# A decoder layer on one core: the first table of expert blocks is built from 20 tiles, turned on VectorE, and the handover to the experts is reordered

## The diff under test

The early table's blocks are counted from 20 tiles (steps 24 to 27), its columns are put in `early_f`, turned by one DVE transpose of 32x32 blocks into `early_row` and copied to `block_tab`, all in steps up to 27. PE's two matmuls and DVE's copy in step 30 are gone. ACT copies the first two transposed blocks before its one-element Gelu. In `expert_act` the read of block c+6 comes last. In steps 31 and later `route_dve_bank` comes ahead of `statistics` on DVE. On POOL `ratio_pool(B + 2)` comes behind `expert_pool(5)` and no longer behind `expert_pool(7)`.

```diff
-EARLY, EARLY_TILES = 30, 22
+EARLY, EARLY_TILES = 30, 20
...
+        early_f = sb("early_f", [P, 2, BLK])
+        early_row = sb("early_row", [P, 2, BLK])
+        unread = sb("unread", [P, 1])
...
-                if not own and isinstance(h, int) and c == B - 2:
-                    nc.tensor.wait_ge(s_qk, 2 * B)
-                    table_pe(0)
...
                     add_result(h, c)
+                    route_dve_bank(h, c)
                     statistics(h, c)
                     yield
-                    route_dve_bank(h, c)
                     route_dve(h, c)
...
         def early_table(c):
             V = nc.vector
-            if c == EARLY_TILES + 3:
+            if c == EARLY_TILES + 4:
                 V.wait_ge(s_begun, EARLY_TILES // 2)
                 blocks_of(cv(C_REGION, E), 0)
-            if c == EARLY_TILES + 4:
+            if c == EARLY_TILES + 5:
                 ends_of_blocks()
-            if c == EARLY_TILES + 5:
                 step_of_table(V.tensor_scalar(skip[:, :], nblocks[:, :], -float(P), float(CAP), ALU.mult, ALU.add))
+            if c == EARLY_TILES + 6:
                 passed_blocks()
-            if c == EARLY_TILES + 6:
-                step_of_table(V.tensor_scalar(block_f[:, 0:1], ...))
-                V.scalar_tensor_tensor(out=block_f[:, 1:2], ...).then_inc(s_block, 1)
-            if c == B - 2:
-                table_to_row(0, 0, EARLY)
+                step_of_table(V.tensor_scalar(early_f[:, 0, 0:1], ...))
+                step_of_table(V.scalar_tensor_tensor(out=early_f[:, 1, 0:1], ...))
+            if c == EARLY_TILES + 7:
+                step_of_table(V.transpose(early_row[0:BLK, :, :]..., early_f[0:BLK, :, :]...))
+                V.tensor_copy(block_tab[0:1, :, 0:EARLY], early_row[0:1, :, 0:EARLY]).then_inc(s_tab, 1)
+                V.wait_ge(s_tab, 1)
...
         def expert_act(h, c, _):
             n = U * h + c
-            if isinstance(h, int) and c + LEAD == EARLY:
-                (waits for the late table, all sent rows, pads)
-            if c >= 0 and block_there(h, c, LEAD):
-                read_rows(h, c, LEAD)
             if block_there(h, c, 0):
                 (Gelu of block n)
             if block_there(h, c, 2):
                 (copy of gotT)
+            if isinstance(h, int) and c + LEAD == EARLY:
+                (the same waits)
+            if c >= 0 and block_there(h, c, LEAD):
+                read_rows(h, c, LEAD)
...
-            nc.scalar.activation(hidden[0:1, 0, 0:1], eps[0:1, 0:1], ACT.Gelu)
             act.wait_ge(s_tab, 1)
-            for c in (-2, -1, 0):
-                expert_act(0, c, None)
+            expert_act(0, -2, None)
+            expert_act(0, -1, None)
+            nc.scalar.activation(unread[0:1, :], eps[0:1, 0:1], ACT.Gelu)
+            expert_act(0, 0, None)
...
-            for c in (5, 6, 7):
+            expert_pool(0, 5, None)
+            ratio_pool(B + 2)
+            for c in (6, 7, 8):
                 expert_pool(0, c, None)
-            ratio_pool(B + 2)
-            expert_pool(0, 8, None)
             expert_pool(0, 9, None)
...
+            nc.vector.memset(early_f[:, :, :], 0.0)
```

More of the change, by code:

```diff
@@ L33 @@
 U = 8
-EARLY, EARLY_TILES = 30, 22
-assert EARLY <= (EARLY_TILES * P * TOPK - E * (P - 1)) // P and EARLY_TILES % 2 == 0
+EARLY, EARLY_TILES = 30, 20
+assert EARLY <= (EARLY_TILES * P * TOPK - E * (P - 1)) // P and EARLY <= BLK and EARLY_TILES % 2 == 0
 C_IDENT = 0
@@ L196, in build @@
         block_f = sb("block_f", [P, 2])
+        early_f = sb("early_f", [P, 2, BLK])
+        early_row = sb("early_row", [P, 2, BLK])
+        unread = sb("unread", [P, 1])
         block_tab = sb("block_tab", [P, 2, BLOCKS], I32)
-        p_blocks = [p_qk[:, 2 * P:4 * P], p_v_bank[:, 0:2 * P]]
+        p_block = p_v_bank[:, 0:2 * P]
         got = sb("got", [P, U, ROW])
@@ L1034, in passed_blocks @@
             step_of_table(V.tensor_reduce(block_sum[:, :], past[:, :, :], AX.X, ALU.add))
[L1036 to L1041, removed]
         def early_table(c):
             V = nc.vector
-            if c == EARLY_TILES + 3:
+            if c == EARLY_TILES + 4:
                 V.wait_ge(s_begun, EARLY_TILES // 2)
                 blocks_of(cv(C_REGION, E), 0)
-            if c == EARLY_TILES + 4:
+            if c == EARLY_TILES + 5:
                 ends_of_blocks()
-            if c == EARLY_TILES + 5:
                 step_of_table(V.tensor_scalar(skip[:, :], nblocks[:, :], -float(P), float(CAP), ALU.mult, ALU.add))
+            if c == EARLY_TILES + 6:
                 passed_blocks()
-            if c == EARLY_TILES + 6:
-                step_of_table(V.tensor_scalar(block_f[:, 0:1], block_sum[:, 0:1], float(E - 1), float(F), ALU.min, ALU.mult))
-                V.scalar_tensor_tensor(out=block_f[:, 1:2], in0=number, scalar=float(P), in1=block_sum[:, 1:2], op0=ALU.mult, op1=ALU.add).then_inc(s_block, 1)
-            if c == B - 2:
-                table_to_row(0, 0, EARLY)
+                step_of_table(V.tensor_scalar(early_f[:, 0, 0:1], block_sum[:, 0:1], float(E - 1), float(F), ALU.min, ALU.mult))
+                step_of_table(V.scalar_tensor_tensor(out=early_f[:, 1, 0:1], in0=number, scalar=float(P), in1=block_sum[:, 1:2], op0=ALU.mult, op1=ALU.add))
+            if c == EARLY_TILES + 7:
+                step_of_table(V.transpose(early_row[0:BLK, :, :].rearrange("p w b -> p (w b)"), early_f[0:BLK, :, :].rearrange("p w b -> p (w b)")))
+                V.tensor_copy(block_tab[0:1, :, 0:EARLY], early_row[0:1, :, 0:EARLY]).then_inc(s_tab, 1)
+                V.wait_ge(s_tab, 1)
         def left_by_early():
@@ L1083, in late_table, with table_pe @@
             V.tensor_scalar(block_f[:, 1:2], block_sum[:, 1:2], late_row[:, 0:1], float(E * CAP), ALU.add, ALU.min).then_inc(s_block, 1)
-        def table_pe(late):
-            nc.tensor.wait_ge(s_block, late + 1)
+        def table_pe():
+            nc.tensor.wait_ge(s_block, 1)
             for which in range(2):
-                mm = nc.tensor.matmul(p_blocks[late][0:1, which * P:(which + 1) * P], block_f[:, which:which + 1], ident, start=True, stop=True)
+                mm = nc.tensor.matmul(p_block[0:1, which * P:(which + 1) * P], block_f[:, which:which + 1], ident, start=True, stop=True)
             mm.then_inc(s_blockT, 1)
@@ L1170, in expert_act @@
                 nc.scalar.copy(gotT[:, c % 2, :], p_gotT[c % 2]).then_inc(s_gT, 1)
+            if isinstance(h, int) and c + LEAD == EARLY:
+                nc.scalar.wait_ge(s_tab, 2)
+                for t in range(4):
+                    nc.scalar.wait_ge(s_sent[t], 16 * TOPK * B // 4)
+                nc.scalar.wait_ge(s_padsent, 16 * (E + 1))
+            if c >= 0 and block_there(h, c, LEAD):
+                read_rows(h, c, LEAD)
         def expert_dve(h, c, cols):
@@ L1236, in _ @@
                 expert_pe(0, c, None)
-            table_pe(1)
+            table_pe()
             expert_steps(pe, expert_pe, 12)
@@ L1360, in _ @@
             expert_dve(0, 11, cols)
-            table_to_row(1, EARLY, BLOCKS - EARLY)
+            dve.wait_ge(s_blockT, 1)
+            nc.vector.tensor_copy(block_tab[0:1, :, EARLY:], p_block[0:1, :].rearrange("p (w b) -> p w b", w=2)[:, :, 0:BLOCKS - EARLY]).then_inc(s_tab, 1)
+            dve.wait_ge(s_tab, 2)
             expert_steps(dve, expert_dve, 12)
```

## What the kernel has to compute

```python
x = x + self_attention(layernorm(x))           # 16 heads of 8, rotary, causal, window 32
x = x + cross_attention(layernorm(x), ctx)     # 16 heads, causal window 16, biases
x = x + ffn(layernorm(x))
# ffn: 8 experts, 2 per token
probs = softmax(x @ gate_w); topw, topi = top_k(probs, 2); topw /= topw.sum()
out[token] = sum over its 2 experts of topw * (gelu(x @ w1[e]) @ w2[e])
```

## Baseline

| | us |
|---|---|
| median of 3 runs | 556.38 (555.62 to 557.83) |
| time of the profiled execution | 551.89 |
| its span | 550.0 |
| PE busy | 478.8 (87%) |
| DVE busy | 378.4 (69%) |
| ACT busy | 332.3 (60%) |
| POOL busy | 309.5 (56%) |

### Profiler output for the unedited kernel

One profiled execution on the slowest core, in us unless ns is written; L12 is line 12 of the kernel. 1 busy time (PEld: TensorE's weight loads), 2 busy tenths in 40 slices (PEclk: granted clock), 3 DMA queues, 4 the chain that ended last, 5 costly groups with the idle time before them and its releaser, 6 DMA issues.

```text
span 550.0 us, 30504 instructions
## 1 busy us (share of the span) xinstructions
PE 478.8 (87%) x11889; PEld 397.1 (72%) x11889; DVE 378.4 (69%) x1330; ACT 332.3 (60%) x981; POOL 309.5 (56%) x417
## 2 busy tenths in 40 slices
PE   2589999999998898899999999887869999999920
PEld 2366777777776676677777777666869999999920
DVE  5467888888886454767977778865766666666626
ACT  3466777778777685778888887774323344334400
POOL 2444545454446352567778787764766555555524
PEclk9999999999999998989999999998989999999985
DMA  9211111111111000011101111112224222222139
GB/s 236 85 58 47 53 57 49 48 57 57 48 49 44 14 18 9 28 33 34 44 29 39 34 38 41 32 34 60 68 69 113 70 70 72 64 60 69 50 136 333
DMA packets 40806, 35.02 MB, mean 64 GB/s; under 512 B 6413, under 2 KB 37263, under 8 KB 40736
## 3 DMA queue, kind: packets, MB, share of 16 engines
q1 hardware_dynamic: 26192, 20.29, 11.9%
q0 software_dynamic: 4320, 8.53, 4.7%
q10 hardware_dynamic: 10224, 5.23, 4.2%
HBM read 18.61 MB, written 11.68 MB: 55 GB/s over the span
## 4 chain that ended last, share of the span: by engine, by line
PE 76%; DVE 7%; issue 7%; DMA 4%; POOL 3%; ACT 1%; SPq 1%; DVEq 0%; POOLq 0%; ACTq 0%
PE p_probsT L562 11%; PE p_scores L1127 10%; PE p_att_bank L552 8%; PE p_scores L442 7%; PE p_qk L1136 5%; PE p_probsT L1136 5%; PE p_scores L490 4%; PE p_v_bank L515 4%; PE p_scores L435 4%; PE p_att_bank L500 3%; PE p_qk L454 2%; PE p_qk L466 2%; PE p_v_bank L531 2%; PE p_att_bank L864 2%; DVE x L334 2%
## 5 line engine op out<-in xcount | busy, mean ns | idle before, releaser
L691 POOL TENSOR_TENSOR k_heads<-qk,consts 128x512 f32<-128x512 f32 x64 | 66.8, 1044 | 94.4 <-DVE qk L753 57.1
L1203 POOL DMA_INDIRECT expert_results<-weighted,result_at x71 | 74.3, 1047 | 54.3 <-DVE weighted L1191 44.2
L1167 ACT ACTIVATE hidden<-p_scores 128x512 f32<-128x512 f32 x71 | 42.4, 597 | 88.9 <-PE p_scores L1127 59.9
L792 DVE TENSOR_REDUCE shift<-p_scores 128x8 bf16<-128x512 f32 (+1 forms) x128 | 73.9, 619 | 22.7 <-PE p_scores L442 22.1
L589 ACT COPY probsT<-p_probsT 128x512 f32<-128x512 f32 x128 | 75.6, 591 | 22.1 <-PE p_probsT L562 21.9
L562 PE MATMUL p_probsT<-consts,probs 128*128 128x128 f32 x512 | 80.4, 281 | 0.5 <-ACT probsT L589 0.2
L1127 PE MATMUL p_scores<-gotT,w_now 128*128 128x128 f32 x568 | 76.9, 279 | 2.0 <-issue 2.0
L595 ACT ACTIVATE probs<-p_scores 128x512 f32<-128x512 f32 x128 | 77.9, 609 | 0.2 <-PE p_scores L490 0.2
L932 POOL DMA_INDIRECT sent_rows<-row,slot_u x64 | 64.6, 1009 | 17.1 <-issue 15.2
L1127 PEld LDWEIGHTS p_scores<-gotT,w_now 128*128 128x128 f32 x568 | 70.4, 195 | 2.5 <-issue 2.2
L648 ACT COPY values<-p_v_bank 32x128 f32<-32x128 f32 x256 | 68.4, 267 | 2.2
(11 more groups left out here) (147 smaller groups left out, 962.6 us busy)
## 6 DMA issues: line engine op xcount, KB each, us to landing
got<-sent_rows ACTq DMA_DIRECT2D x65, 66.0 KB, 1.9
swapped<-raw SPq DMA_DIRECT2D x64, 64.0 KB, 1.9
w<-w_in SPq DMA_DIRECT2D x32, 128.0 KB, 2.3
back<-expert_results SPq DMA_DIRECT2D x8, 512.0 KB, 6.6
ctxT<-ctxT_in SPq DMA_DIRECT2D x32, 64.0 KB, 2.0
out<-x SPq DMA_DIRECT2D x8, 256.0 KB, 5.2
x<-x_in SPq DMA_DIRECT2D x4, 448.0 KB, 9.3
expert_results<-weighted,result_at POOLq DMA_INDIRECT x71, 2.4
```

The source lines that it names most:

```text
L691: nc.gpsimd.tensor_tensor(k_heads[:, :, BLK:], qk[:, 1:2, :].to_broadcast([P, G, P]), cv(C_HEAD, G).unsqueeze(2).to_broadcast([P, G, P]), ...
L792: nc.vector.tensor_reduce(shift[:, half * 8:half * 8 + 8], p_scores[:, half * 8:half * 8 + 8, low:WIN], AX.X, ALU.max).then_inc(s_max, 1)
L1203: nc.gpsimd.indirect_dma_start(out=results, out_offset=bass.IndirectOffsetOnAxis(ap=result_at[:, slot:slot + 1], axis=0), in_=weighted[:, ...
```

## Forecast, written ahead of the run

PE bounds the experts' loop and a DVE and POOL chain the drain before it. Terms 1.4 + 2.4 + 0.4 - 0.9 + 0 = 3.3, plus 0.3 for PE, give 3.6 us: 552.8 from 556.38, range 550.6 to 556.7.

## On the chip

Run time went down by 1.1%.

| | before | after |
|---|---|---|
| median of 20 runs each, us | 557.09 (553.18 to 561.68) | 552.44 (546.73 to 557.03) |
| time of the profiled execution, its span | 551.89, 550.0 | 553.26, 551.5 |
| mean of all executions with a recorded clock | 556.8 (78) | 552.5 (26) |
| mean granted clock of TensorE in them | 0.9635 | 0.9681 |

The ratio is 0.9894, 95% interval 0.9865 to 0.9923; it leaves out executions over 1.5% above the fastest of their kernel (five after, one before), which the medians hold (552.44/557.09 = 0.9917). The change is faster by 0.8 to 1.1%: 4.7 us by the medians and 5.9 by the ratio, against 3.6 forecast. 552.8 was forecast and 552.4 came, but from a median before of 557.09 and not the 556.38 that the forecast started from.

A forecast was written before the change was run, and what follows sets the result against it.

The forecast's parts named there:

- The handover: Between step 30 and block 0: earlier table and weights start PE's up matmuls 2.5 us earlier, 0.3 of it from step 30.
- The read: ACT's read of block 6, now behind Gelu, delays step 31's attention copy and L864 by 1.1 us, leaving 1.4 of 2.5.
- PE's late Gelus: Drain: four PE waits of 0.7 to 1.1 us vanish but are off the chain; value 0, bounds 0 and 0.7 us.
- The ratio: Step 34's ratio made on POOL behind block 4 removes DVE's 2.38 us of idle time; bounds 1.0 and 2.38.
- The sums: Places' sums ahead of the statistics in step 31 help PE, not the chain: 0, bounds -0.3 and +0.5 us.
- The table's operations: Early table's operations moved to steps 24 to 27 cost as much as before: 0, bounds -1.0 and +1.0 us.
- one of my signs of being wrong: Steps 24 to 28 longer in sum than before by over 1 us would show the prediction wrong.
- The loop's half chance: PE idles up to 2.9 us before the late table; a clock fall costs 1.7 us, half taken: -0.9.
- The +0.4 at the handover: PE idles only 1.9 us at the handover and may stay at full clock: half of 0.86 us gained.
- The half-left rival: Clock falls before the loop (-0.8) and POOL's queue makes the ratio 1.2 us late: 1.6 us gained, 554.8; chance 0.20.
- the slower one: Reads behind Gelu delay attention's copies by 1.15 us at five drain places: 1.0 us slower, 557.4; chance 0.08.
- the change doesn't do what it says: Four loaded steps cost 1.0, block 0's weights come no earlier, the clock falls: 0.4 us gained, 556.0; chance 0.10.

The follow-up runs named there:

- y2: The kernel before with only the early table's part of the change (reads, sums and ratio as before): ratio 0.9993, median 555.89 us.
- x2: The changed kernel with the ratio of step 34 back behind the results of blocks 5 and 6: 0.9903 of the kernel before.
- z1: The kernel before with everything in the change but the early table (reads behind Gelu, sums ahead of statistics, ratio behind block 4): 0.9954 of before.
- z2: The kernel before with only the ratio of step 34 moved behind block 4: 0.9948 of the kernel before.
- x3: The changed kernel with each read of rows ahead of Gelu again: 0.9876 of the kernel before.
- z4: z3 with the early table's operations spread three each over steps 24 to 27, turn and copy in 28: 0.9884 of before, 548.57 us.
- x1: The changed kernel run again without an edit: 0.9899 of the kernel before, median 552.52 us.
- x4: The changed kernel with the places' sums behind the statistics again: 0.9923 of the kernel before, median 553.94 us.
- y3: The changed kernel with eight additional identity matmuls on PE before block 0's up matmuls: 0.9893 of the kernel before.
- y4: The changed kernel with SP reading blocks 0 to 7 and block 0's first weights copied in step 30: 0.9876 of before, median 548.56 us.
- z3: y4 with the ratio of step 32 ahead of the sending of tile 27's rows on POOL: 0.9864 of before, median 547.54 us.
- series x: The runs x1 to x4 on one chip, the changed kernel and three variants, where the kernel before had a mean of 557.5 us.

## Looking back

### Why the prediction was right

**The handover.** Forecast 0.3 from step 30 and 2.5 in all at the first up matmuls. Measured: step 30 to E 0.35 shorter, E to the first up matmuls 1.91, together 2.26. VectorE's weights were the next late thing, as said. What reaches the chain is less: at L986 of step 32 the first pair has 0.35 + 0.87 = 1.2 us, against 1.8 forecast with the clock's 0.4, with the clock low for 3.4 us longer and not shorter. **The read**: forecast 1.1 us at L864, measured 0.77 (y2 against x2) and 0.85 (z1 against z2). PE's late Gelus off the chain: right (x3). But PE's four waits didn't vanish as I said, they changed their cause: 0.70 to 0.90 us for Gelu before, 0.69 to 0.95 us for ACT's copy of the next rows after. One of each, before and then after:

```profile
399.71 1.16 PE L1136 MATMUL p_probsT<-w_now,hidden 128*128 128x128 f32 x8 [0.82 <-ACT hidden L1167]
...
401.80 1.13 PE L1121 MATMUL p_scores<-gotT,w_now 128*128 128x128 f32 x8 [0.84 <-ACT gotT L1157]
```

At the loop I said 0; it is 0.3 shorter with the reads behind Gelu (113.38 in six kernels, 113.70 to 113.76 in four, where the clock stayed up).

**The ratio**: forecast 2.38, measured 2.48 in the traces, by x2 and z2 too, and 2.9 us in z2's time; x2's time alone doesn't show it. By z2 it is more than half of the gain, from three lines.

**The sums**: 0 forecast with 0.5 as the bound, 0.4 measured.

**The table's operations**: 0 forecast, bounds at 1.0. Steps 25 to 28 took 24.1 before and 25.0 to 25.4 after: +1.1 us in the first pair, just over the bound. With it one of my signs of being wrong, steps 24 to 28 longer by over 1 us, was barely met (1.04). Over steps 24 to 29, leaving out traces with a low clock in them, it is about +1.0 (35.9 to 36.0, 36.5 to 37.5). It is the term that was mis-sized most. I reckoned "the same number in as many steps costs as much again". But a group lengthens the step behind it: steps 26 and 27 took 6.6 us each after the change, 6.15 and 6.23 before, and step 25 took 6.05 in place of 5.52 for the group now in step 24. Whether the longer groups of four and five are the reason isn't shown: z4 has three in each, and its steps 26 and 27 still took 6.35 and 6.47. Nor is the size sure to half a microsecond: z1 and z2 were 0.5 us shorter there than before with the same code.

**The clock.** The loop's half chance was right in kind: of the eight traces with the ratio moved and 2.8 to 3.0 us of idle time in front of the late table (after, x1, x4, y3, y4, z1, z3, z4) it fell in three (y3, z3, z4), and the loop then took 114.7 to 115.0 in place of 113.4. The +0.4 at the handover was wrong in sign for some executions: in four traces of the change and its close variants with the same 2.07 us of idle time (after, x1, x3, x4) the clock fell and stayed low 3.4 to 10.2 us, in two (x2, y2) not at all. More time at 1.2 GHz goes with a later L986 of step 32: 19.42 us behind E at 0, 20.99 at 6.8, 22.35 at 10.2, so 0.2 us for each of the first 6.8 and 0.4 for each of the last 3.4.

**The sum.** In the first pair of traces it is -0.35 (step 30) - 3.31 (drain) - 0.39 (loop) + 1.06 (steps 25 to 28) = -3.0 us, against -3.6 forecast. The means have more, 4.3 over all executions and 4.8 within the series. Over all executions with a recorded clock its mean is 0.9635 before and 0.9681 after; two times what is missing to 1, times the span, is the time at 1.2 GHz: 40.6 and 35.1 us. Some 19 us of it lie behind the last down matmul in nearly every trace, where PE has no work; what differs is the rest. A line through each kernel's executions rises by 0.4 us per microsecond of it (0.39 and 0.41). If that holds between the kernels too, 5.5 us less make some 2 of the 4.3, and about 2 are left at equal clocks (within series x it is 4.9, of which 2.8, and 2 are left again). The profiled execution of before had 33 us of it, 8 under its mean: by the line that is 3 of the 5 us by which it lay under the median. That the change itself lowers this time, and where, isn't shown: the traces catch single executions.

So the total is in part luck. The path and the largest term, the ratio, were right; the table's +1.1 was missing, the clock's part of the gain wasn't forecast, these two went opposite ways, and the median before had moved by 0.7. The total was nearer than its terms.

The half-left rival fell in the change (no late POOL, and the clock fell in front of the late table in only some traces), and so did the slower one: at the other four places ACT's reads cost nothing that x3 shows. The rival "the change doesn't do what it says" had its 1.0 us for the table's steps right, but the handover kept most of its gain.

### What to carry to other kernels

When two engines hand a chain to each other, look first for a small operation that waits in a queue behind large ones nobody is waiting for: find it as the idle time in front of its reader, and check what its own inputs allow. Compare stages from a common event and not spans, since one execution differs from the next by more than the change: step 24 began up to 5 us apart from trace to trace. Where work ahead of a full stretch is made shorter, ask whether the engine that fills the stretch now idles just before it; the stretch then can start at half clock (three of eight traces here).

### What the runs showed that I had not expected

- In the kernel before TensorE spends 25 to 53 us at 1.2 GHz, about 19 of them after the last down matmul; the rest differs from one execution to the next, and at 0.4 us of time each it goes with much of the spread of its times (551 to 562 us).
- Equal idle time doesn't give equal clocks: 2.07 us before the first up matmuls led to 0, 0, 3.4, 6.8, 6.8 and 10.2 us at 0.5. With eight small matmuls in that gap (y3) the clock was at 1.00 in the one trace there is, as it was in x2 and y2 without them.
- In the twelve traces other than those of the kernel before, a clock that fell at the handover never fell again near the loop's start (after, x1, x3, x4, z1, z2), and one that held at the handover fell there in five of six (x2, y2, y3, z3, z4, not y4). Both traces of the kernel before have both falls. So what is gained at the handover can be lost in front of the loop; why isn't shown.
- The read behind Gelu makes the hardware loop 0.3 us shorter, but not evenly: behind the first turn of eight blocks, each takes 15.17 us with the reads behind Gelu, and 15.17 to 15.32 with them ahead. What happens in the longer turns isn't settled.
- No drain was seen beside the activation table's load: in each of the 14 traces it ran 1.28 us, began 0.02 us after ACT's previous operation and its ACTIVATE followed 0.01 us later (after: 376.51 and 377.81). The first Gelu, at 379.12, had not to wait for it.
